# Eight h_lo and the routing weights on GpSimd in the first feed-forward layer, and another order at the attention's end

**Profiler page.** One profiled execution on the slowest core, in us unless ns is written; L12 is line 12 of the kernel. 1 busy time (PEld: TensorE's weight loads), 2 busy tenths in 40 slices (PEclk: granted clock), 3 DMA queues, 4 the chain that ended last, 5 costly groups with the idle time before them and its releaser, 6 DMA issues. The chain is left out here.

```text
span 501.2 us, 12246 instructions
## 1 busy us (share of the span) xinstructions
PE 453.2 (90%) x3935; PEld 318.4 (64%) x3935; DVE 423.8 (85%) x1162; ACT 298.7 (60%) x627; POOL 147.3 (29%) x194
## 2 busy tenths in 40 slices
PE   0789999999999798999999999968899999999996
PEld 0445555666666476778888888853555666666664
DVE  3689999999999973799999999964588999999996
ACT  3655555555555576677878787644745555555553
POOL 2205499900000235345445464524320000000000
PEclk9999999999999989999999999976899999999999
DMA  6101320000000000000000000000000000000002
GB/s 216 32 1 33 98 78 1 2 0 0 0 0 0 3 1 1 1 1 2 0 0 0 0 0 0 2 0 0 1 3 2 1 0 0 0 0 0 0 0 84
DMA packets 6703, 7.06 MB, mean 14 GB/s; under 512 B 818, under 2 KB 5170, under 8 KB 6676
## 3 DMA queue, kind: packets, MB, share of 16 engines
q1 hardware_dynamic: 6532, 6.33, 4.1%
q10 hardware_dynamic: 144, 0.39, 0.2%
HBM read 5.67 MB, written 1.05 MB: 13 GB/s over the span
## 5 line engine op out<-in xcount | busy, mean ns | idle before, releaser
L330 ACT ACTIVATE h_hi<-h 128x512 f16<-128x512 f32 x144 | 90.7, 630 | 134.7 <-DVE h L848 134.7
L848 DVE SCALAR_TENSOR_TENSOR h<-bank,gate_s 128x512 f32<-128x512 f32 x144 | 99.4, 690 | 31.0 <-ACT gate_s L325 23.3
L1220 PE MATMUL bank<-w_hi,h_hi 128*128 (+1 forms) x576 | 106.1, 221 | 13.5 <-DVE h_lo L854 8.8
L1234 PE MATMUL bank<-xt_hi,w_hi 128*128 128x512 f16 x288 | 111.8, 388 | 2.4 <-DVE xt_lo L770 2.4
L1235 PE MATMUL bank<-xt_hi,w_lo 128*128 128x512 f16 x288 | 111.9, 389 | 0.0
L1236 PE MATMUL bank<-xt_lo,w_hi 128*128 128x512 f16 x288 | 111.9, 388 | 0.0
L1220 PE MATMUL bank<-w_hi,h_lo 128*128 (+1 forms) x576 | 105.6, 220 | 0.0
L1220 PE MATMUL bank<-w_lo,h_hi 128*128 (+1 forms) x576 | 105.5, 220 | 0.0
L854 DVE TENSOR_TENSOR h_lo<-h,h_hi 128x512 f16<-128x512 f32 x136 | 96.8, 712 | 0.1
L837 DVE SCALAR_TENSOR_TENSOR x<-bank,wts,x 128x128 f32<-128x128 f32 x288 | 86.4, 342 | 2.0 <-POOL wts L696 1.4
L325 ACT ACTIVATE gate_s<-bank 128x512 f32<-128x512 f32 x144 | 83.7, 581 | 3.0 <-PE bank L1236 3.0
(11 more groups left out here) (168 smaller groups left out, 824.8 us busy)
## 6 DMA issues: line engine op xcount, KB each, us to landing
wf<-in_w_ffn SPq DMA_DIRECT2D x8, 384.0 KB, 3.7
x<-in_x SPq DMA_DIRECT2D x4, 256.0 KB, 4.7
out_dram<-x SPq DMA_DIRECT2D x4, 256.0 KB, 2.3
cst<-in_consts SPq DMA_DIRECT2D x1, 455.0 KB, 5.1
wf<-in_w_ffn ACTq DMA_DIRECT2D x1, 384.0 KB, 3.9
wqkvg<-in_w_qkvg SPq DMA_DIRECT2D x1, 256.0 KB
wslots<-in_w_slots SPq DMA_DIRECT2D x3, 64.0 KB
wo<-in_w_out SPq DMA_DIRECT2D x1, 64.0 KB
```

Of the source, the lines that this page charges most:

```text
L330: act.activation(h_hi[:, g, ih, :], h32[:, ih, :], ACT.Copy).then_inc(hhi_done, 1)
L848: nc.vector.scalar_tensor_tensor(h32[:, ih, :], up_ps[ih][:, :], HS / (XS * WS), gate_s[:, ih, :], ALU.mult, ALU.mult).then_inc(hmul_done, 1)
L1220: i = mm(dst, hp[:, g, ih, c * P:(c + 1) * P], wcols(wp, e, at, D), start=(k == 0), stop=(k == 3 * IH - 1))
L1234: mm(ps[:, :], wcols(w_hi, e, at, P), xt_hi[:, ts], start=True, stop=False)
```

**Timings so far.**

| what | us |
|---|---|
| median of 3 runs | 502.81 (502.51 to 502.88) |
| the profiled execution, its own time | 503.0 |
| its span | 501.2 |
| TensorE matmul busy | 453.2 (90%) |
| VectorE busy | 423.8 (85%) |
| ScalarE busy | 298.7 (60%) |
| GpSimd busy | 147.3 (29%) |

**Computes.**

```
x = x + 0.5 * ffn(layernorm(x))
x = x + attn(layernorm(x))
x = x + 0.5 * ffn(layernorm(x))

ffn(x):  shared = (silu(x @ gate_s.T) * (x @ up_s.T)) @ down_s.T
         probs = sigmoid(x @ router_w.T + routing_bias)
         scores, indices = top_k(probs, 2); scores /= sum(scores)
         w = zeros(t, 8); w[token, indices] += scores
         combined = sum over experts e of w[:, e] * ((silu(x @ gate_e) * (x @ up_e)) @ down_e)
         return shared + combined
```

**Patch.** In the first layer, the h_lo of the eight units of expert 0 move from VectorE (rest_of of its step, in the diff rest_even and rest_odd) to GpSimd, which also makes the routing's weigh and weights there; VectorE's wait for the finished weights (routed) moves from the end of expert 0 to group 2 of expert 1. GpSimd does this ahead of its expert splits.

At the attention's end the order on each engine is changed. TensorE makes the first two units and turn_o of chunk 15 ahead of the turn of group 1, and the turn of group 3 earlier. The turn of group 3 goes to bank 7 and waits for the last add_y; the router goes to bank 6 and waits for the third xt_lo. ScalarE copies o of chunk 15 ahead of the first half, and makes xn and xt_hi of group 3 earlier. GpSimd makes the root of group 1 ahead of gate_o, and those of groups 2 and 3 ahead of all h_lo. VectorE makes centre of group 1 after moments of group 2, and the first hidden after the last add_y and the last moments.

```diff
-        xt_ps = [bank[6:8], bank[6:8], [bank[6], bank[6]]]
-        router_ps = [bank[5][:, 0:NC * ER], bank[7][:, 0:NC * ER]]
+        xt_ps = [bank[6:8] * 2, bank[6:8] * 2, [bank[6]] * 3 + [bank[7]]]
+        router_ps = [bank[5][:, 0:NC * ER], bank[6][:, 0:NC * ER]]
...
             o_square(*fifteen)
             apply(2, 1)
+            copy_o(*out15)
             half(1, 0, 0, True, 0)
-            copy_o(*out15)
             high(2, 1)
...
             high(2, 2)
+            apply(2, 3)
             half(1, 0, 1, True, 1)
-            apply(2, 3)
+            high(2, 3)
             half(1, 0, 2, True, 0)
             half(1, 0, 2, True, 1)
-            high(2, 3)
...
+            def route_weights(f):
+                pool.wait_ge(route_step, 8 * f + 7)
+                if f:
+                    pool.wait_ge(added, 2 * SPF)
...
             tokens(0, 0, NG)
+            for u in range(IH * NG):
+                rest_of(u, u // IH, u % IH)
+            route_weigh(0)
+            route_weights(0)
 
 
             pool.wait_ge(route_step, 8)
...
             root_o(*out14)
+            tokens(2, 1, 2)
             gate_o(*fifteen)
-            tokens(2, 1, 2)
             root_o(*out15)
-            tokens(2, 2, 3)
-            rest_of(IH * SPF, 0, 0)
-            tokens(2, 3, NG)
-            for u in range(1, IH * NG):
+            tokens(2, 2, NG)
+            for u in range(IH * NG):
                 rest_of(IH * SPF + u, u // IH, u % IH)
...
-            def step(f, e, g, e2, extras=(None, None), own_rest=True):
+            def step(f, e, g, e2, extras=(None, None), rest_even=True, rest_odd=True):
...
-                    if not (e2 is None and g == 0 and ih == 0) and (own_rest or ih):
+                    if not (e2 is None and g == 0 and ih == 0) and (rest_odd if ih else rest_even):
                         rest_of(u - 1, (g - (ih == 0)) % NG, 1 - ih)
...
-                    step(f, 0, 0, None, (route_best, None))
-                    step(f, 0, 1, None, (route_which, route_sum))
-                    step(f, 0, 2, None, (route_inverse, route_share))
+                    step(f, 0, 0, None, (route_best, None), False, False)
+                    step(f, 0, 1, None, (route_which, route_sum), False, False)
+                    step(f, 0, 2, None, (route_inverse, route_share), False, False)
                     split_expert(1)
-                    step(f, 0, 3, None, (route_pick, route_weigh))
-                    route_weights(f)
-                    routed(f, 8)
+                    step(f, 0, 3, None, (route_pick, None), False, False)
...
                         for g in range(NG):
-                            step(f, e, g, e - 1)
+                            if e == 1 and g == 2:
+                                routed(f, 8)
+                            step(f, e, g, e - 1, rest_even=(e > 1 or g > 0))
...
             norm_shares(*fifteen)
-            centre(2, 1)
             norm_squares(*out15)
             norm_variance(*out15)
             moments(2, 2)
+            centre(2, 1)
             norm_apply(*out15)
             first = IH * SPF
-            hidden(1, first, 0, False)
             add_y(*out15)
             moments(2, 3)
+            hidden(1, first, 0, False)
             low_part(2, 1)
             centre(2, 2)
             hidden(1, first + 1, 1, False)
             hidden(1, first + 2, 0, False)
+            centre(2, 3)
             low_part(2, 2)
             hidden(1, first + 3, 1, False)
-            centre(2, 3)
-            for j in range(2):
-                add_half(1, 0, 0, j)
-                hidden(1, first + 4 + j, j, False)
             low_part(2, 3)
+            add_half(1, 0, 0, 0)
+            hidden(1, first + 4, 0, False)
+            add_half(1, 0, 0, 1)
+            hidden(1, first + 5, 1, False)
             route_z(1)
...
+                elif k == 2 and g == 3:
+                    pe.wait_ge(S["y_added"], NC)
                 elif k == 2:
                     pe.wait_ge(xt_lo_done, n)
...
                 if f and g == 0:
-                    pe.wait_ge(S["y_added"], NC)
+                    pe.wait_ge(xt_lo_done, NG * 2 + 3)
...
             outputs(*fifteen)
+            unit(1, 0, 0, 0, False)
+            unit(1, 0, 0, 1, False)
+            turn_o(*out15)
             turn(2, 1)
-            unit(1, 0, 0, 0, False)
-            turn_o(*out15)
-            unit(1, 0, 0, 1, False)
             out_proj(*out15)
             unit(1, 0, 1, 0, False)
             turn(2, 2)
             unit(1, 0, 1, 1, False)
             down_half(1, 0, 0, 0)
+            turn(2, 3)
             unit(1, 0, 2, 0, False)
             down_half(1, 0, 0, 1)
             unit(1, 0, 2, 1, False)
             down_half(1, 0, 1, 0)
-            turn(2, 3)
```

More of the change, by code:

```diff
@@ L309, in high @@
                     act.wait_ge(S["projected"], NC)
-                act.activation(xt_hi[:, g * GW:(g + 1) * GW], xt_ps[k][g % 2][:, :], ACT.Copy,
+                act.activation(xt_hi[:, g * GW:(g + 1) * GW], xt_ps[k][g][:, :], ACT.Copy,
                                scale=XS).then_inc(xt_hi_done, 1)
@@ L554, in tokens, with rest_of, route_weigh @@
                     root(rstd[:, g, :], mv[:, g, :, 1], NG * f + g)
+            def rest_of(u, g, ih):
+                pool.wait_ge(hhi_done, u + 1)
+                nc.gpsimd.tensor_tensor(h_lo[:, g, ih, :], h32[:, ih, :], h_hi[:, g, ih, :],
+                                        ALU.subtract).then_inc(hlo_done, 1)
+            def route_weigh(f):
+                pool.wait_ge(route_step, 8 * f + 6)
+                for k in range(2):
+                    i = nc.gpsimd.tensor_tensor(pick[:, k, :, :], pick[:, k, :, :],
+                                                share[:, :, k:k + 1].broadcast_to([P, NC, ER]), ALU.mult)
+                i.then_inc(route_step, 1)
+            def route_weights(f):
+                pool.wait_ge(route_step, 8 * f + 7)
+                if f:
+                    pool.wait_ge(added, 2 * SPF)
+                nc.gpsimd.tensor_tensor(wts[:, :, 1:E], pick[:, 0, :, :], pick[:, 1, :, :], ALU.add).then_inc(route_step, 1)
             tokens(0, 0, NG)
+            for u in range(IH * NG):
+                rest_of(u, u // IH, u % IH)
+            route_weigh(0)
+            route_weights(0)
             pool.wait_ge(route_step, 8)
@@ L678, in before @@
                 tokens(2, 0, 1)
[L680 to L696, removed]
             tokens(1, 0, NG)
@@ L769, in low_part @@
                 dve.wait_ge(xt_hi_done, NG * f + g + 1)
-                nc.vector.scalar_tensor_tensor(xt_lo[:, g * GW:(g + 1) * GW], xt_ps[f][g % 2][:, :], XS,
+                nc.vector.scalar_tensor_tensor(xt_lo[:, g * GW:(g + 1) * GW], xt_ps[f][g][:, :], XS,
                                                xt_hi[:, g * GW:(g + 1) * GW], ALU.mult,
@@ L1184, in turn @@
                 for c in range(GT):
-                    i = nc.tensor.transpose(xt_ps[k][g % 2][:, c * P:(c + 1) * P], xn[:, g % 2, c, :], ident)
+                    i = nc.tensor.transpose(xt_ps[k][g][:, c * P:(c + 1) * P], xn[:, g % 2, c, :], ident)
                 i.then_inc(xt_turned, 1)
```

**Estimate beforehand.** TensorE bounds the long feed-forward tails; it waits for VectorE's h_lo in the first opening, and handovers bound the attention's end. 503.0 - 2.4 - 2.8 = 497.8, less 0.2 for the median: 497.6 us, range 495.8 to 500.5.

**After the run.** The edit saved 0.77% of the run time.

The changed kernel takes 499.0 us (median of five runs, 497.7 to 500.44), the kernel before beside it 502.81 (501.74 to 504.33): a ratio of 0.9923, 95% interval 0.9904 to 0.9941. The forecast was 497.6. The five runs follow the mean granted clock of TensorE: 0.979 gave 500.44, 0.985 gave 499.0 and 499.26, 0.990 gave 497.82 and 497.7. The profiled run was the slowest of them, 500.44, so its rows show the unlucky end.

A forecast was written before the change was run, and what follows sets the result against it.

The forecast's parts named there:

- First layer, steps 1 to 4: First layer's opening: h_lo leave VectorE, hidden and TensorE come earlier; 2.4 us taken for the layer.
- step 4: First layer: TensorE reaches the unit that stood at 44.93 at 42.4, 2.5 us earlier.
- Step 1: First layer: one h_lo leaves VectorE's queue ahead of the fourth hidden, 0.60 us earlier, at 30.46.
- Exclusion: Rival: VectorE instructions with two SBUF inputs beside moved GpSimd instructions lose 1.16 us each; up to 8.1, 505.7; chance 0.04.
- Attention's end, steps 1 to 4: Attention's end: norm_apply ends at 337.6, add_y 5.0 us earlier, second xt_lo 3.2 earlier, hidden of 362.00 2.8 earlier.
- step 5: Attention's end: VectorE's routing runs nearly unbroken to TensorE's last stop at 378.58, so 2.8 us goes through.
- the lower bound: Attention's end gains below 0.4 us if the two moved units run at 1.2 GHz, add_y 2.4 later; full speed taken.
- the upper bound: Attention's end gains above 3.9 us: a half-clock stretch just ahead of outputs may fall elsewhere, 1.1 allowed.
- the units run at 1.2 GHz: Rival: at the attention's end the moved units run at half clock, second gain 0.4 us, time 500.0; chance 0.14.
- The first layer gives nothing: Rival: collisions of GpSimd's subtractions with h_lo after 44.93 eat the 2.4 us, time 500.0; chance 0.11.
- no effect: Rival: freed VectorE time lies beside the circle, add_y comes no earlier than 342; time 502.8; chance 0.04.
- The upper pair: Rival: first layer and attention's end both reach their upper ends, 502.8 - 7.5 = 495.3; chance 0.05.

The follow-up runs named there:

- without subtraction: Changed kernel with GpSimd's w_lo of experts 3 to 8 set to zero instead of subtracted: 496.58 us, ratio 0.9875.
- without split: Changed kernel with GpSimd's scale, cast and subtraction for experts 3 to 8 all replaced by writes of zeros: 494.22 us, ratio 0.9825.
- the second of after: The changed kernel run again unedited for a second profile: median 499.01 us, ratio 0.9936; the profiled run took 497.75.
- the end alone: Kernel before with only the attention's end part of the change: 499.57 us, ratio 0.9954.
- the zeros: Changed kernel with nine matmuls of zeros in TensorE's last short stops of the attention: 496.0 us, ratio 0.9862.
- the turn first: Changed kernel with nine matmuls of zeros, and TensorE's second turn again ahead of the first two units: 501.72 us, ratio 0.9986.
- one part each: Kernel before with only the first layer's part, 501.35 us, and kernel before with only the attention's end part, 499.57 us.
- the pieces: Changed kernel with nine matmuls of zeros, and GpSimd's subtraction for experts 3 to 8 in six pieces of 128 columns: 496.45 us, ratio 0.9891.

**Why the prediction was right, and where it was off.**

**First layer, steps 1 to 4.** Right: no stop near 44, seven of the eight h_lo of GpSimd at 1.16 to 1.17 and one at 1.24, the ninth hidden at 40.13 (forecast 40.71). The opening gave more than the 2.5 of step 4: 3.29 at the unit that stood at 44.93. Step 1 had taken one h_lo out of the queue ahead of the fourth hidden; it was two, and that hidden came at 29.84, not at 30.46. The mis-sized term is the one behind it, where I took meetings with GpSimd's instructions to come out even: one at 51.32 gave back 1.25, and 1.95 is left instead of 2.4. So two errors cancel in part. The two kernels without subtraction and without split show that these meetings are the cause. I had also counted subtractions alone. The scale and the cast hold an h_lo as well, and the stop at 45.87 is theirs.

**Exclusion.** The rival that it would decide the time on the moved instructions fell: of the eight moved h_lo one lost 0.08. The Trainium skill (SBUF — State Buffer, "Who interferes with whom") says that a VectorE instruction with two SBUF inputs contends with a GpSimd instruction that reads SBUF and not with one that only writes. The zeros of the kernel without a split agree (0.68 beside a write at 44.55), and so do the h_lo beside subtraction, scale and cast here (1.77, 0.98, 1.18). A wait for the whole instruction is not what the rows show: before, a scale ran from 42.44 to 44.59, and the h_lo behind the hidden at 42.91 took its usual 0.68 beside it:

```profile
43.51 0.68 DVE L854 TENSOR_TENSOR h_lo<-h,h_hi 128x512 f16<-128x512 f32 x1
```

The rows give an estimate of how long each one holds. An h_lo of 0.68 that ends when the slow ones end would start 0.69 after the scale (42.91 against 42.22), 0.69 after the cast (45.13 against 44.44) and 1.51 after the subtraction (52.41 against 50.90; before, 63.98 against 62.47). So a scale of 2.15 held an h_lo about as long as a cast of 0.82, and a subtraction nearly to its end.

**Attention's end, steps 1 to 4.** Right with a clock that holds: norm_shares to add_y 4.39 and to xt_lo 7.76, and, in the profiles of three kernels (the second of after, the end alone, the zeros), 40.86 to 40.89 from norm_shares to the last stop. That is 3.2 us under before, where I had 2.8 (step 5). The turn's place is needed for it: with the turn first, the other new orders gain nothing.

**The clock** is where the median went. The step that failed is the choice at the lower bound, "I take full speed, as TensorE now goes from outputs into the units with no stop". No stop between outputs and the units is not enough: the half clock was there already when outputs began. The full clock that I read for outputs in the earlier trace rows had come back only 0.3 us ahead of them, behind the half-clock stretch (329.4 to 332.6 above) that the upper bound speaks of and the earlier trace rows does not show. In the changed kernel such a stretch starts near 328 in both profiles, behind the same short stops; in the second it is over at 331, in the first it covers outputs and both units. That costs the first profile 0.9 ahead of norm_shares and 1.7 behind it. The forecast's rival "the units run at 1.2 GHz" said 500.0; the runs at a clock of 0.979 took 500.2 to 500.65, those at 0.990 to 0.993 took 497.24 to 497.82, and the medians of 499.0 lie between. It was no either-or between forecast and rival, then, but a draw in every run. The zeros show the cause in the profile: with the clock at 1.00 from 324 to 339, add_y follows norm_shares by 4.38 and outputs come earlier too. Their 496.0 lies below the forecast; part of that comes from the stretch at 172 to 180, which this kernel's profile does not have and which the zeros do not touch.

**The other rivals.** "The first layer gives nothing" and "no effect" fell by the kernels with one part each, 1.4 and 3.2 us. The upper pair (495.3) was reached only with zeros or with work left out.

What stays open: why the half clock lasts 3 us in one run and 10 in another of the same program, behind the same stops. With zeros in these stops it stays away up to the end of outputs in all four profiles that have them; no run tells what draws one run from another, and why the pieces' runs still spread by 2.9 us is not shown.

**What to carry to other kernels.**

Where a pipeline drains into short handovers, ask at which clock TensorE enters the stretch, not only whether it stops there. Where a half-clock stretch stands near, price work that is moved onto the path at both clocks, and take more than one profile. A few matmuls of zeros in the stops can then pay: here 1.15 us against one profile and 3.8 against the other. When work goes to a second engine that reads the same memory, list every instruction of that engine which can lie beside the critical ones, one-input copies too, and expect part of the gain back where the phases shift. Put the blocked instruction behind what is ready: the transposes of one group ahead of two ready units cost 5.7 us, with the half clock that came behind their stop.

**What the hardware showed that was not expected.**

- A scale or a cast of GpSimd, one input each, slows a subtraction of VectorE beside it: 0.98 and 1.18 us instead of 0.68 when the subtraction starts 0.39 and 0.19 into them. One that starts 1.07 into a scale of 2.15 is not slowed (0.68, before). Writes of zeros do not slow it (0.68 at 44.40).
- GpSimd's own instructions vary too: its 128x768 subtraction takes 1.64 to 2.13 us and its scale 2.13 to 2.38.
- The same program's time goes with the granted clock from run to run, 500.2 to 500.65 at 0.979 and 497.7 to 497.82 at 0.990. With nine matmuls of zeros four runs lie within 0.9 us; with the same zeros and the pieces, five lie within 2.9.
